# Moving own parts and slot terms of a graph layer's edge blocks to GpSimd

**Profiler page.** How to read it: one execution, slowest core, us unless ns; L and a number is a source line. 1 busy time by engine, 2 the same in 40 slices (tenths; PEclk the granted TensorE clock), 3 DMA queues, 4 the chain that set the end, 5 groups by cost and what they waited for, 6 DMA issues and landing times. The chain is left out here.

```text
span 2866.4 us, 31361 instructions
## 1 busy us (share of the span) xinstructions
PE 2440.4 (85%) x10813; PEld 1546.1 (54%) x10813; DVE 1592.6 (56%) x3667; ACT 830.6 (29%) x1868; POOL 585.8 (20%) x563
## 2 busy tenths in 40 slices
PE   3899957999966898895587999999999889959886
PEld 1356427999954777773453455444554434445343
DVE  9999453132444777776226999546983453531100
ACT  0156001111112666672112466114650200011010
POOL 0000533455303444430111000000000101012212
PEclk9899977999987999997598999999999989979998
DMA  4000553776734555551534554213531531459996
GB/s 137 1 1 20 155 162 123 249 237 218 267 82 124 153 153 153 153 120 44 179 115 172 190 169 157 91 63 121 195 120 40 178 141 43 136 205 365 361 358 202
DMA packets 155788, 440.93 MB, mean 154 GB/s; under 512 B 24797, under 2 KB 45005, under 8 KB 149776
## 3 DMA queue, kind: packets, MB, share of 16 engines
q1 hardware_dynamic: 117824, 344.70, 35.1%
q0 software_dynamic: 37808, 94.23, 13.0%
HBM read 394.74 MB, written 43.90 MB: 153 GB/s over the span
## 5 line engine op out<-in xcount | busy, mean ns | idle before, releaser
L2249 PE MATMUL psum<-x_res,HH 125*128 125x512 f32 (+1 forms) x960 | 348.3, 521 | 10.6 <-DVE x_res L2453 10.0
L2249 PEld LDWEIGHTS psum<-x_res,HH 125*128 125x128 f32 x960 | 180.4, 191 | 167.9 <-issue 144.1
L1586 POOL DMA_INDIRECT hg<-HT,srcidx x196 | 191.8, 979 | 262.5 <-PE psum L1712 138.4
L847 POOL DMA_INDIRECT recd<-edge_records,edge_slots x160 | 192.9, 1206 | 246.4 <-DVE Sh L653 165.7
L1754 ACT ACTIVATE hg<-hg,ex 128x129 f32<-128x129 f32 x784 | 235.1, 388 | 1.6
L1712 PE MATMUL psum<-hg,Dh 128*125 128x258 f32 x784 | 208.4, 425 | 3.7 <-ACT hg L1754 3.2
L2239 PE MATMUL psum<-W,XO 128*125 128x512 f32 x480 | 207.4, 593 | 0.0
L1712 PEld LDWEIGHTS psum<-hg,Dh 128*125 128x125 f32 x784 | 160.0, 209 | 36.3 <-ACT hg L1754 3.9
L1228 PE MATMUL psum<-xgT,w 128*128 128x187 f32 x1024 | 172.2, 328 | 2.9 <-DMA w<-in_L_ffn_w 2.8
L1228 PEld LDWEIGHTS psum<-xgT,w 128*128 128x128 f32 x1024 | 165.6, 193 | 7.6 <-DMA w<-in_L_ffn_w 5.0
L1237 PE MATMUL psum<-sums_room,w 128*128 128x187 f32 x1024 | 166.1, 322 | 0.0
(11 more groups left out here) (567 smaller groups left out, 4004.4 us busy)
## 6 DMA issues: line engine op xcount, KB each, us to landing
w<-in_L_ffn_w SPq DMA_DIRECT2D x64, 1024.0 KB, 16.9
wd<-in_L_ffn_W_down SPq DMA_DIRECT2D x24, 2560.0 KB
MK<-CT SPq DMA_DIRECT2D x80, 625.0 KB
wu<-in_L_ffn_W_up SPq DMA_DIRECT2D x8, 2730.0 KB
wd_ahead<-in_L_ffn_W_down SPq DMA_DIRECT2D x6, 2560.0 KB
rows<-ROWS POOLq DMA_DIRECT2D x24, 625.0 KB, 6.9
w<-in_L_ffn_W SPq DMA_DIRECT2D x18, 512.0 KB
t<-in_L_ffn_tv_W SPq DMA_DIRECT2D x16, 512.0 KB
```

The costliest lines, as they stand in the source:

```text
L847: g.nc.gpsimd.indirect_dma_start(out=g.recd, out_offset=bass.IndirectOffsetOnAxis(ap=g.posi[:, c:c + 1], axis=0), in_=g.E8[:, c, :], in_of ...
L1586: pool.indirect_dma_start(out=hg[j % RING][:, c, :], out_offset=None, in_=g.HT, in_offset=bass.IndirectOffsetOnAxis(ap=g.srcidx[:, j * CH ...
L2249: return pe.matmul(flat[:, at:at + x1 - x0], HH[:, k, h * DH + c * 128:h * DH + c * 128 + 128], z[n % 4][:, x0:x1], start=(k == 0 and i < ...
```

**Starting point.**

| what | before |
|---|---|
| median of 3 runs | 2869.72 us (2868.33 to 2872.61) |
| profiled execution, its own time | 2868.65 us |
| span of the profile | 2866.4 us |
| TensorE busy | 2440.4 us (85%) |
| VectorE busy | 1592.6 us (56%) |
| ScalarE busy | 830.6 us (29%) |
| GpSimd busy | 585.8 us (20%) |
| mean granted TensorE clock | 0.917 |

**Reference program.**

```python
h = (x @ W).reshape(n, H, C)
a_src = (h * att_src[None]).sum(-1)
a_dst = (h * att_dst[None]).sum(-1)
...
alpha = a_src[src] + a_dst[dst] + a_edge
alpha = jax.nn.leaky_relu(alpha, NEG_SLOPE)
amax = jax.lax.stop_gradient(jax.ops.segment_max(alpha, dst, num_segments=n))
ex = jnp.exp(alpha - amax[dst])
denom = jax.ops.segment_sum(ex, dst, num_segments=n)
att = ex / (denom[dst] + 1e-16)
msg = h[src] * att[:, :, None]
out = jax.ops.segment_sum(msg, dst, num_segments=n).reshape(n, H * C) + bias
```

**Modification.**

`own_parts` and `q` get three buffers each and are made by GpSimd, the parts of block j-1 and the slot terms of block j-2 right ahead of the gathers of block j. The running maximum is taken straight from `qm`, without waiting for `over`. Two fillers stand ahead of a look-up instead of five.

```diff
@@ -1535,12 +1535,12 @@
     dve, pe, act, pool, sp = nc.vector, nc.tensor, nc.scalar, nc.gpsimd, nc.sync
     HW, N4, RING = NH * (DH + 1), CH * NH, 6
     hg = [s.sb(f"hg{u}", [128, CH, HW + NH + 6]) for u in range(RING)]
-    own_parts = s.sb("own_parts", [128, CH, 6])
+    own_parts = [s.sb(f"own_parts{u}", [128, CH, 6]) for u in range(3)]
     TERMS, TOP = 64, 64 + 3 * N4
     drow = [s.sb(f"targets{u}", [128, BLK], F16) for u in range(3)]
     Dh, DT = [s.sb(f"Dh{u}", [128, CH, TP]) for u in range(3)], [s.sb(f"DT{u}", [TP, BLK]) for u in range(2)]
     mb, junk = s.sb("mb", [TP, BLK], BF16), s.sb("junk", [TP, NH, BLK])
-    q = s.sb("q", [128, CH, NH])
+    q = [s.sb(f"q{u}", [128, CH, NH]) for u in range(3)]
     qT = [s.sb(f"qT{u}", [TOP, 128], BF16) for u in range(2)]
     qm, over = s.sb("qm", [TP, NH]), [s.sb(f"over{u}", [TP, NH]) for u in range(2)]
     rise, r = s.sb("rise", [TP, NH]), [s.sb(f"r{u}", [TP, NH]) for u in range(3)]
@@ -1550,6 +1550,7 @@
     loaded = [s.sig(f"counts_loaded{u}") for u in range(3)]
     rows, turned, rowsT, spread, top = [s.sig(n) for n in ("rows", "turned", "rowsT", "spread", "top")]
     newmax, looked, alpha, expd = [s.sig(n) for n in ("newmax", "looked", "alpha", "expd")]
+    terms = s.sig("slot_terms")
     risen, scale, scaled = s.sig("risen"), s.sig("scaled"), s.sig("scaled_by_act")
     summed, added, onehot = s.sig("summed"), s.sig("added"), s.sig("onehots")
     step = Chain(dve, v)
@@ -1581,22 +1582,31 @@
             if j >= RING:
                 pool.wait_ge(*summed.at(j - RING + 1))
             elif j >= 2:
-                pool.wait_ge(*rows.at(j - 1))
+                pool.wait_ge(*turned.at(j - 1))
+            if j >= 1:
+                pool_parts(j - 1)
+            if j >= 2:
+                pool_slot_terms(j - 2)
             for c in range(CH):
                 pool.indirect_dma_start(out=hg[j % RING][:, c, :], out_offset=None, in_=g.HT,
                                         in_offset=bass.IndirectOffsetOnAxis(
                                             ap=g.srcidx[:, j * CH + c:j * CH + c + 1], axis=0)
                                         ).then_inc(*gathered[j % RING].up(16))
-
-    def dve_parts(j):
-        dve.wait_ge(*rows_in(j))
-        if j:
-            dve.wait_ge(*turned.at(j))
-        dve.tensor_copy(own_parts[:], hg[j % RING][:, :, HW + NH:HW + NH + 6]).then_inc(*rows.up())
-
-    def dve_slot_terms(j):
-        dve.wait_ge(*rows_in(j))
-        step(dve.tensor_tensor(q[:], hg[j % RING][:, :, HW:HW + NH], rec(j)[:, :, 2:6], ALU.add))
+        pool_parts(NB - 1)
+        for j in range(NB - 2, NB):
+            pool_slot_terms(j)
+
+    def pool_parts(j):
+        pool.wait_ge(*rows_in(j))
+        if j >= 3:
+            pool.wait_ge(*turned.at(j - 2))
+        pool.tensor_copy(own_parts[j % 3][:], hg[j % RING][:, :, HW + NH:HW + NH + 6]).then_inc(*rows.up())
+
+    def pool_slot_terms(j):
+        pool.wait_ge(*rows_in(j))
+        if j >= 3:
+            pool.wait_ge(*alpha.at(j - 2))
+        pool.tensor_tensor(q[j % 3][:], hg[j % RING][:, :, HW:HW + NH], rec(j)[:, :, 2:6], ALU.add).then_inc(*terms.up())
 
     def dve_onehots(j):
         dve.wait_ge(*loaded[j % 3].at(16 * (j // 3 + 1)))
@@ -1625,16 +1635,17 @@
         step(dve.scalar_tensor_tensor(qm[:], qm[:], 0.2, qm[:], ALU.mult, ALU.max))
         if j >= 2:
             dve.wait_ge(*scale.at(j - 1))
-        step(dve.tensor_tensor(over[j % 2][:], qm[:], M, ALU.subtract))
-        dve.scalar_tensor_tensor(M, over[j % 2][:], 0.0, M, ALU.max, ALU.add).then_inc(*newmax.up())
+        dve.tensor_tensor(over[j % 2][:], qm[:], M, ALU.subtract)
+        dve.tensor_tensor(M, qm[:], M, ALU.max).then_inc(*newmax.up())
 
     def dve_alpha(j):
         u = j % 2
         dve.wait_ge(*looked.at(j + 1))
+        dve.wait_ge(*terms.at(j + 1))
         if j >= 2:
             dve.wait_ge(*expd.at(j - 1))
         look = g.PS[:, 5, 0:CH * 8].rearrange("p (c k h) -> p c k h", c=CH, k=2)
-        step(dve.tensor_tensor(al[u][:], q[:], look[:, :, 0, :], ALU.add))
+        step(dve.tensor_tensor(al[u][:], q[j % 3][:], look[:, :, 0, :], ALU.add))
         step(dve.scalar_tensor_tensor(al[u][:], al[u][:], 0.2, al[u][:], ALU.mult, ALU.max))
         dve.tensor_tensor(al[u][:], al[u][:], look[:, :, 1, :], ALU.subtract).then_inc(*alpha.up())
 
@@ -1652,17 +1663,12 @@
 
     def dve_program():
         dve.nop().then_inc(*selected.up())
-        dve_parts(0)
         dve_onehots(0)
-        dve_parts(1)
         tiles = {}
         for j in range(NB):
             tiles[j] = tile_of(dve, j)
             dve_largest(j)
             dve_new_max(j, tiles[j])
-            if j + 2 < NB:
-                dve_parts(j + 2)
-            dve_slot_terms(j)
             if j >= 2:
                 dve_add_sums(j - 2, tiles[j - 2])
             dve_alpha(j)
@@ -1676,7 +1682,7 @@
         pe.wait_ge(*rows.at(j + 1))
         if j:
             pe.wait_ge(*rowsT.at(j))
-        pe.matmul(g.PS[0:3 * N4, 4, 0:128], own_parts[:].rearrange("p c n -> p (c n)").bitcast(BF16), g.identb[:],
+        pe.matmul(g.PS[0:3 * N4, 4, 0:128], own_parts[j % 3][:].rearrange("p c n -> p (c n)").bitcast(BF16), g.identb[:],
                   start=True, stop=True)
         pe.matmul(g.PS[TERMS:TOP, 4, 0:128],
                   term_parts[:, j * CH:(j + 1) * CH, :, :].rearrange("p c k h -> p (c k h)"), g.identb[:],
@@ -1696,7 +1702,7 @@
         b = tile_of(pe, j)
         if j:
             pe.wait_ge(*alpha.at(j))
-        keep_clock(g, g.PS[:, 5, 128:BLK], 5)
+        keep_clock(g, g.PS[:, 5, 128:BLK], 2)
         pe.wait_ge(*newmax.at(j + 1))
         for c in range(CH):
             ins = pe.matmul(g.PS[:, 5, c * 8:c * 8 + 8], DT[j % 2][:, c * 128:(c + 1) * 128], am(b),
```

**Outcome.** Run time went up by 1.4%.

| what | before | after |
|---|---|---|
| median | 2869.02 us (8 runs) | 2910.47 us (7 runs) |
| ratio after / before | | 1.0145, 95% interval 1.0127 to 1.0162 |
| span of the profiled execution | 2866.4 us | 2904.7 us |
| first gather to last sum of the stage, from the profile | 888.1 to 1306.1 = 418.0 us | 886.4 to 1347.1 = 460.7 us |
| the rest of the span | 2448.4 us | 2444.0 us |

A forecast was written before the change was run, and what follows sets the result against it. GpSimd was to bound the stage at 8.4 us a block: last own parts near 1300 instead of 1282.0 us, some 5 us back in the tail, sum +13 us. Predicted 2882 us, range 2858 to 2912.

The forecast's parts named there:

- What set the pace before: Second graph layer, 49 blocks: the loop from VectorE to TensorE and back sets the pace, 8.09 us a block; gathers run ahead.
- That GpSimd would become the pacer: Gather issue on GpSimd: waiting for block j-1 to land makes its period 8.3 or 8.4 us, above 7.7 and 8.09.
- the landing: Last gather issue's end to VectorE getting the rows, block 0: 2.83 us; 3.8 us instead would add 48 more us.
- a drained tail: End of the stage, after the last own parts near 1300 us: some 5 us come back.
- The two small operations and the gaps around them: GpSimd's added work each block: estimated 0.2 us for each of two operations and 0.3 us between.
- That the shorter loop would save about 0.3 us a block: VectorE without copy, add and one maximum wait: loop falls to about 7.7 us; if it shows, 2856 us; chance of faster 0.22.
- the copy and the add that leave VectorE: Work taken off VectorE in each block: 0.18 and 0.17 us.
- A filler: Ahead of TensorE's look-up: estimated 0.2 us each, three of five saved only in blocks where TensorE comes late.
- The rival of a lower clock: Experiments' Theory B, not in the prediction: three fillers fewer lower TensorE's clock and slower sums pace the stage; no chance given.

**Why the direction was right and the size too small.**

**The main cause.** With the change GpSimd copies the own parts of block j-1 right before it issues the gathers of block j, so it waits for four transfers that it has just issued. Its period becomes 4.80 us of issuing, 3.32 us until the rows have landed and 0.79 us up to the next issue: 8.9 us, where the stage had run at 8.0 us a block. Over 48 blocks that is (8.90 - 8.03) x 48 = 42 us, and the stage from the first gather to the last sum grew from 418.0 to 460.7 us. The cause is shown from both sides. Taken away (the same operations on GpSimd, one block later, all else as changed), the kernel took 2867.4 us where the kernel before took 2879.5 us. Added alone to the kernel before, with nothing moved, the same wait gave 2903.9 us, 24 us more. In sessions where the kernel before took 2879 us, the whole change cost 27 us; in the first, where it took 2869 us, 41 us. That difference of 10 us in the kernel before is unexplained.

**What set the pace before.** The prediction said that no block after the second waits for its gathers, and that the loop of VectorE and TensorE sets the pace. The first holds: in the kernel before TensorE waited for the own parts twice, 12.9 us, and with the wait gone it does so twice again, 14.4 us. The second fits the traces, in which GpSimd waited 138.4 us for TensorE's sums before the change, but no run took the loop apart.

**That GpSimd would become the pacer.** It named this mechanism and its price, 8.3 to 8.4 us a block. The mechanism is what was measured. The price was too low, and this is the step that failed: the landing was put at 2.83 us a block and took 3.32 us, and 5 us were credited for a drained tail that gave nothing. So 13 us were forecast and 41 us came.

- The landing was sized by one reading, 2.83 us at block 0. The mean over 44 blocks is 3.32 us, the median 3.01 us, the shortest 2.65 us and the longest 4.36 us. These 0.5 us x 48 are 24 us, the larger part of the miss. It comes mostly from a group of slow blocks: 28 blocks took 2.92 us on average, near the one reading, and 16 took 4.04 us. Blocks 18, 26, 35, 38 and 41, counted from 0, and the last five took 3.6 us or more in every trace with the wait, with the whole change (twice), with five fillers (twice) and with the wait alone. What those blocks have in common stays open. The Trainium skill, "DMA: Bandwidth & Descriptors", section "Anatomy of one DMA — SWDGE (gpsimd) path", fits a transfer issued from GpSimd with about 2.0 us plus its bytes at 436 GB/s. A gather here has 128 rows of 526 floats, 269 KB, so an estimate by that page is 2.6 us. The trace lies above it: only the shortest landing, 2.65 us, comes near, and it is counted from the end of the last of four issues; from that issue's start it is 3.6 us, and 4.3 us on average.
- The two small operations and the gaps around them were set at 0.7 us and measured 0.79 us; a small miss of 4 us. But the size came this near by luck. In the kernel with only the wait, GpSimd has neither operation, and 0.72 us still pass from the rows' landing to its next issue. So most of this time passes between the end of the wait and the next issue in any case, and the two operations add less than 0.1 us to it.
- A drained tail was to give 5 us back. From the last own parts to the last sum passed 24.1 us before and 24.3 us after, so nothing came back. A likely reason is that in the kernel before, too, own parts were made only two blocks ahead, and two blocks were left to work off; this was not tested.

The prediction had also taken 8.4 us for a period whose terms add up to 8.33 us, 3 us in all. So the sum is 13 + 24 + 4 + 5 - 3 = 43 us, near the 41 us measured.

**That the shorter loop would save about 0.3 us a block.** The one-step maximum and two fillers alone gave 2865.7 us, 14 us under the kernel before on the same chip (0.29 us x 48). That the number agrees is in part luck: the stage in that trace is only 4 us shorter than in the trace of the kernel before from another session (413.9 and 418.0 us), and the prediction put most of the saving on the copy and the add that leave VectorE. The kernel that moves these too, without the wait, stood at 2867.4 us, no better. In the trace of the kernel before, the new maximum's last step starts at 1113.52 us in one block, the copy at 1113.60 and the add at 1113.70. So the two take about 0.1 us each of VectorE's time, not 0.18 and 0.17 us, and they stand behind the step that TensorE's look-up waits for. A filler took 0.33 us on average in that trace, where the prediction had put 0.2 us. With the wait in GpSimd's stream, none of this saving is seen.

**The rival of a lower clock.** The granted clock in the middle of the stage did fall, to 0.85, and five fillers bring it to 0.88. But on one chip the change took 2905.6 us with two fillers and 2903.1 us with five. The kernel with two fillers and the one-step maximum alone had a clock of 0.91 from 1000 to 1100 us and 0.90 from 1100 to 1200 us, lower than the 0.94 and 0.92 of the kernel before, and it was 14 us faster. The wait alone, with all five fillers, gave 0.91 and 0.89. So both the wait and the missing fillers lower the clock, and it isn't what costs the time.

**What to carry to other kernels.**

An engine that issues transfers in order must not be given work that waits for the transfer it has just issued: the landing then adds to the issuing instead of lying under it, and the run-ahead that buffers were paid for is lost. If such work is moved there, it should be placed so many steps behind the issue that its data has long landed; one block was enough here. And when a latency becomes a term of a period, take its mean over many loaded steps and not one reading: here most steps were near the first reading, and a third of them, over 1 us longer, made most of the difference.

**What the runs showed that was not expected.**

- A pause of GpSimd for landed rows is about as long whether it does two small operations after it or none: 4.11 and 4.00 us from the last issue's end to the next issue. The rows were there after 3.3 us in both. From then on it took 0.72 us to the next issue with nothing to do, and 0.79 us with a copy and an add of 0.2 us each.
- Waits of GpSimd for its own transfers are mostly listed as "issue" in the change (144.7 us), and as a wait for the transfer in the kernel with the bare wait (176.1 us). The word of a row is not enough; what follows the gap in the timeline tells.
- Two fillers in place of five, with the wait present, lowered the granted clock by 0.03 in the stretch from 1000 to 1100 us (0.02 in a second pair of traces), and the kernel was none the slower for it beyond 2.5 us.
